# Attention and feed-forward pipeline: another order of the copies, row sums and output projection around the last unit of an iteration

## The chip, the cores and the metric

The kernel runs on one core of one Trainium2 chip, as one program. The metric is the device time of one execution in microseconds. Engines: TensorE (PE; its weight loads are PEld), VectorE (DVE), ScalarE (ACT), GpSimd (POOL), and SyncE (SP), which issues the transfers.

## What is computed

The input is `x` of 8 batches, 512 tokens, 128 channels, all in fp32. First comes one layer of causal attention with 16 heads of 8 and a LayerNorm; it fills the first 580 us and is not touched here. Then six layers follow, each of local attention and a gated feed-forward, and a last LayerNorm:

```python
for i in range(DEPTH):                                   # 6
    x = attn_layer(shift_tokens(x), Wqkv[i], ...) + x    # 16 heads of 64, windows of 32 tokens that look back one window
    x = ffn_layer(shift_tokens(x), ...) + x              # LayerNorm, a * gelu(gate), 341 inner channels
...
def attn_layer(x, Wqkv, qs, ksc, Wo):
    q, k, v = heads of x @ Wqkv
    q = l2norm(q) * qs; k = l2norm(k) * ksc              # then rotary with scales
    sim = q @ k^T * 8 within a window and the one before, masked
    return softmax(sim) @ v, heads joined, @ Wo
```

## The kernel before

An iteration is one batch in one layer, 48 in all. It has 8 units: the 2 halves of the heads (8 heads each) times 4 blocks of 128 tokens. Every engine runs a function `step(n)` for n = 0, 1, 2, ..., written out in full; each engine has its own fixed order within a step, and semaphores tie them together. The units are in a software pipeline. With m = n−1, m2 = n−2 and m3 = n−3, step n does this:

- TensorE: turns the probabilities `pr` of m3; projects Q and K, then V, of n; the scores of m2 (`kT` by `qT` into the bank `SB_`); the values of m3 (`pT` by windows of V, into `OB`); turns keys and queries (`qkr`) of m; turns the divided result `on` of m3. The keys and `pr` share one bank (`KB`), V and the queries another (`VB`).
- ScalarE: copies the turned `pr` out as `pT` (m3); copies Q and K to `raw` and squares them to `sq` (n); copies V to `vn` (n); `exp` of m2; writes the mask into `SB_` for the next scores; copies the keys to `kT` in two halves (m); copies the result to `oT` (m3); copies the queries to `qT` (m).
- VectorE: row maximum `mx` and subtraction `sm` (m2), division to `on` (m3), sums of squares `ss` (n), row sums `lsum` and reciprocal `rl` (m2), the rotation's cosine product and addition (n), the scaling to `qkr` (n).
- GpSimd: the rotation's sine product, and the power −0.5 of `ss` to `rn` (n). SyncE: the transfers of `vn` into the two window tensors, ten for most units.

Beside the units of an iteration run the output projection and the feed-forward of the iteration before, and the end of the feed-forward of the one before that. `feeds(n)` gives (f, v): iteration f is at its step v, 0 to 10, where v modulo 8 is the step's unit u. In each engine `ff(n, spot)` puts that work at fixed spots of the step. On TensorE spot 3 is behind V, spot 0 behind the values, spots 1 and 2 at the end of the step. `out(f, c)` is one of the 8 matmuls of the output projection (out 0 to out 7), summed in the bank `FB`; it reads `oT`, out 4 to 7 its second half. VectorE's spot 0 opens its step: there, at v = 4, it adds the projection to `stream` in two halves. Then come the LayerNorm by a centring matmul (`center`), a square (`fsq`), variance matmuls, `rn`'s like (`frs`, turned too) and `fxn`; gate and up matmuls, gelu, `fh`, and the down matmuls.

Waits that matter: the turn of `pr` waits for `exp` of its unit and for `kT` of the unit after it; scores wait for the mask and `qT`; the turn of `on` for VectorE; out 4 for all copies of `oT`. Only gelu and `exp` need tables of their own, so ScalarE loads a table twice in an iteration.

Of the kernel before, what the change touches and what calls it, by code (L numbers as in the profile page):

```python
# [23 lines left out]
ALU = mybir.AluOpType  # L24
ACT = mybir.ActivationFunctionType
# [5 lines left out]
P = 128  # L31
# [95 lines left out]
def build(nc, x, wq1_d, wk1_d, wv1_d, wqkv_d, qs_d, ks_d, wo_d, lng_d, lnb_d, w1_d, b1_d, w2_d, b2_d,  # L127
          rot_d, masks_d, ident_d, parts_d, out):
    with ExitStack() as ctx:
# [305 lines left out]
        def _(act):  # L435
# [80 lines left out]
            def step(n):  # L516
                l, b, it, u, hf, j = unit_of(n)
                m, m2, m3 = n - 1, n - 2, n - 3
                if 0 <= m3 < N:

                    act.wait_ge(pt_done, m3 + 1)
                    need(act, pv_done, m3)
                    nc.scalar.activation(pT[:].rearrange("p h t -> p (h t)"), KB, ACT.Copy).then_inc(pt_copied, 1)  # L523
                if n < N:

                    act.wait_ge(proj_done, n + 1)
                    need(act, sin_done, n)
                    need(act, cos_done, n)
                    nc.scalar.activation(raw.rearrange("p h d -> p (h d)"), QK.rearrange("p a n -> p (a n)"),  # L529
                                         ACT.Copy).then_inc(raw_done, 1)  # L530
                    need(act, red_done, n)
                    nc.scalar.activation(sq.rearrange("p h d -> p (h d)"), QK.rearrange("p a n -> p (a n)"),  # L532
                                         ACT.Square).then_inc(sq_done, 1)
                if n < N:

                    act.wait_ge(v_done, n + 1)
                    need(act, pv_done, n - 2)
                    nc.scalar.activation(vn[:, n % 3].rearrange("p r h d -> p (r h d)"), VB, ACT.Copy).then_inc(v_copied, 1)  # L538
                ff(n, 0)
                if 0 <= m2 < N:  # L540

                    act.wait_ge(sub_done, m2 + 1)
                    need(act, pt_done, m2)
                    need(act, sum_done, m2)
                    nc.scalar.activation(pr[:], sm[:], ACT.Exp).then_inc(exp_done, 1)
                if 0 < m < N:

                    act.wait_ge(sub_done, m)
                    first = 0 if m % NT else 2 * WIN
                    nc.scalar.activation(SB_.rearrange("p (h k) -> p h k", k=2 * WIN),  # L550
                                         masks[:, first:first + 2 * WIN].unsqueeze(1).broadcast_to([P, HH, 2 * WIN]),
                                         ACT.Copy).then_inc(mask_done, 1)
                if 0 <= m < N:

                    mj = m % NT
                    act.wait_ge(kt_done, m + 1)
                    need(act, s_done, m)
                    for r in range(2):
                        rows = slice(64 * r, 64 * r + 64)
                        nc.scalar.activation(kT[rows, :, r, PAD + mj * P:PAD + (mj + 1) * P],  # L560
                                             KB[rows, :].rearrange("p (h t) -> p h t", t=P), ACT.Copy).then_inc(kt_copied, 1)
                ff(n, 1)
                if 0 <= m3 < N:

                    it3, hf3, j3 = m3 // UNITS, m3 % UNITS // NT, m3 % NT
                    act.wait_ge(ot_done, m3 + 1)
                    need(act, y_half, 2 * it3 - 1 + hf3)
                    nc.scalar.activation(oT[:, hf3 * HP:(hf3 + 1) * HP, j3 * P:(j3 + 1) * P],  # L568
                                         OB.rearrange("p (h t) -> p h t", t=P), ACT.Copy).then_inc(ot_copied, 1)
                if 0 <= m < N:  # L570

                    act.wait_ge(qt_done, m + 1)
                    nc.scalar.activation(qT[:].rearrange("p h t -> p (h t)"), VB, ACT.Copy).then_inc(qt_copied, 1)  # L573
                ff(n, 2)

            def gelu(f, c, bank):
                m = FCH[c]
# [5 lines left out]
            def ff(n, spot):  # L583

                for f, v in feeds(n):
                    if (v, spot) == (4, 1):
                        act.wait_ge(dev_done, f + 1)
                        need(act, var_done, f)
                        nc.scalar.activation(fsq[:], F1, ACT.Square).then_inc(fsq_done, 1)
                        need(act, xn_done, f)  # L590
                        nc.scalar.activation(fd[:], F1, ACT.Identity, scale=lng[:, f // B:f // B + 1]).then_inc(fdg_done, 1)
                    if (v, spot) == (6, 2):
                        gelu(f, 0, FB)
                        gelu(f, 1, F1)
                    if (v, spot) == (7, 0):
                        gelu(f, 2, FB)

            for n in range(N + LAG):
# [16 lines left out]
        def _(dve):  # L615
# [125 lines left out]
            def step(n):  # L741
# [20 lines left out]
                if n < N:  # L762
# [1 line left out]
                    dve.wait_ge(sq_done, n + 1)  # L764
                    need(dve, clamp_done, n)
                    nc.vector.tensor_reduce(ss[:], sq, AX.X, ALU.add).then_inc(red_done, 1)  # L766
                if 0 <= m2 < N:

                    dve.wait_ge(exp_done, m2 + 1)
                    nc.vector.tensor_reduce(lsum[:], pr[:], AX.X, ALU.add).then_inc(sum_done, 1)  # L770
                    dve.wait_ge(sum_done, m2 + 1)
                    need(dve, o_done, m2)
                    nc.vector.reciprocal(rl[:], lsum[:]).then_inc(rl_done, 1)
                ff(n, 1)
                if n < N:

                    dve.wait_ge(raw_done, n + 1)
                    dve.wait_ge(tab_done, l + 1)
                    need(dve, norm_done, n)
                    nc.vector.tensor_tensor(qc.rearrange("p (a h) d -> p a h d", a=2),  # L780
                                            raw.rearrange("p (a h) d -> p a h d", a=2),
                                            tab[:, l % 2, 2 * j, :].rearrange("p (a o d) -> p a o d", a=2, o=1)
                                            .broadcast_to([P, 2, HH, D]),
                                            ALU.mult).then_inc(cos_done, 1)
                    dve.wait_ge(cos_done, n + 1)
                    dve.wait_ge(sin_done, n + 1)
                    nc.vector.tensor_tensor(qc.rearrange("p h (t f) -> p h t f", t=2),  # L787
                                            qc.rearrange("p h (t f) -> p h t f", t=2),
                                            qs_.rearrange("p h (t f) -> p h t f", t=2)[:, :, ::-1, :],
                                            ALU.add).then_inc(add_done, 1)  # L790
                ff(n, 2)
                if n < N:

                    dve.wait_ge(rn_done, n + 1)
                    dve.wait_ge(add_done, n + 1)
                    need(dve, qt_done, n)
                    nc.vector.tensor_tensor(qkr[:], qc, rn[:].unsqueeze(2).broadcast_to([P, 2 * HH, D]),  # L797
                                            ALU.mult).then_inc(norm_done, 1)

            def gated(f, c, bank):  # L800
                m = FCH[c]
# [79 lines left out]
        def _(pe):  # L881
# [164 lines left out]
            def step(n):  # L1046
                l, b, it, u, hf, j = unit_of(n)
                m, m2, m3 = n - 1, n - 2, n - 3
                if 0 <= m3 < N:

                    pe.wait_ge(exp_done, m3 + 1)
                    pe.wait_ge(kt_copied, 2 * min(m2 + 1, N))
                    for h in range(HP):
                        last = turn(KB[:, h * P:(h + 1) * P], pr[:, 2 * h:2 * h + 2, :].rearrange("p h d -> p (h d)"))
                    last.then_inc(pt_done, 1)
                if n < N:

                    if b == 0 and j == 0:
# [6 lines left out]
                    for i in range(2):  # L1065
# [5 lines left out]
                    wv = wqkv[:, 2 * INNER + hf * 512:2 * INNER + (hf + 1) * 512].rearrange("p (h r d) -> p r h d", r=2, d=D)  # L1071
                    nc.tensor.matmul(VB.rearrange("p (r h d) -> p r h d", r=2, d=D), stream[:, batch(b, at, P)], wv,  # L1072
                                     start=True, stop=True).then_inc(v_done, 1)
                ff(n, 3)
                if 0 <= m2 < N:

# [44 lines left out]
                ff(n, 1)  # L1121
                ff(n, 2)

            def gate(f, c, bank):
                m = FCH[c]
                nc.tensor.matmul(bank[0:m, :], w1[:, FF + c * P:FF + c * P + m], fxn[:], start=True, stop=True).then_inc(gate_done, 1)  # L1126
# [16 lines left out]
            def ff(n, spot):  # L1143

                for f, v in feeds(n):
# [13 lines left out]
                    if (v, spot) == (2, 2):  # L1159
                        if bb == 0:  # L1160
                            need(pe, ff_added, 2 * f)
                            pe.wait_ge(w1_in, l * 16 + 16)
                            for i in range(2):
                                for c in range(NF):
                                    m, at = FCH[c], i * FF + c * P
                                    last = nc.tensor.matmul(F1[0:m, i * NF + c:i * NF + c + 1], w1[:, at:at + m], lnb[:, l:l + 1],
                                                            start=True, stop=True)
                            last.then_inc(bias_done, 1)
                        pe.wait_ge(ot_copied, (f + 1) * UNITS)
                        out(f, 4)  # L1170
                    if v == 3 and spot < 3:
                        out(f, 5 + spot)
                    if (v, spot) == (4, 0):
                        pe.wait_ge(y_added, 2 * f + 2)
                        need(pe, ff_added, 2 * f)
                        if bb == 0:
# [80 lines left out]
```

## Time and profile before

| | |
|---|---|
| median of 3 runs | 4181.9 us (4180.99 to 4183.8) |
| the profiled execution | 4181.26 us, span 4179.4 us |
| mean granted clock of TensorE | 0.985 of full speed |
| busy in the span | PE 91%, DVE 84%, ACT 71%, POOL 54% |

The profiled execution's own time has 1.9 us around its span. Times in the rows further down count from the start of the span.
### The profile page before, as it was taken

How to read it: one execution, taken by the hardware profiler on the slowest of the kernel's cores; microseconds unless marked ns; L12 is line 12 of the kernel's file. 1: busy time of each engine (PE TensorE's matmuls, PEld its weight loads, DVE VectorE, ACT ScalarE, POOL GpSimd, SP SyncE). 2: the span in 40 equal slices, each digit the busy share in tenths (PEclk: the TensorE clock that was granted, in tenths of full speed). 3: DMA queues.
4: the chain of work that ended last, by engine and by line, in shares of the span. 5: the costliest groups of instructions: out<-in, count | busy, mean ns of one | idle time of the engine just before them, and what ended most of it. 6: DMA issues, size and time to landing. Idle time of an engine off the chain costs nothing.

```text
span 4179.4 us, 104655 instructions
## 1 busy us (share of the span) xinstructions
PE 3803.0 (91%) x39020; PEld 2307.4 (55%) x39020; DVE 3519.3 (84%) x4720; ACT 2965.8 (71%) x4841; POOL 2272.7 (54%) x1242
## 2 busy tenths in 40 slices
PE   6878769999999999999999999999999999999995
PEld 3434335555556555565555555555655555555553
DVE  5666659889889888889888898888898888889885
ACT  3444447777777777777777777777777777777773
POOL 1000046666666666666666666666666666666662
PEclk9999989999999999999999999999999999999997
DMA  2000002222222222222222322222222222222221
GB/s 64 3 5 3 3 23 60 58 57 57 64 71 63 56 59 57 73 67 56 58 57 56 80 60 57 58 56 68 72 58 57 56 58 76 64 56 57 57 56 35
DMA packets 282819, 224.92 MB, mean 54 GB/s; under 512 B 68342, under 2 KB 275828, under 8 KB 282356
## 3 DMA queue, kind: packets, MB, share of 16 engines
q1 hardware_dynamic: 282356, 218.70, 20.7%
q8 instruction: 297, 4.87, 0.5%
q14 instruction: 166, 1.36, 0.1%
HBM read 21.33 MB, written 2.10 MB: 6 GB/s over the span
## 4 chain that ended last, share of the span: by engine, by line
issue 35%; PE 26%; POOL 21%; DVE 11%; ACT 7%; POOLq 0%; ACTq 0%; DVEq 0%
POOL rn L415 11%; POOL heads_qk L404 9%; PE banks L1066 8%; PE banks L1087 5%; PE banks L883 4%; PE banks L1072 4%; ACT kT L560 3%; PE banks L1126 3%; DVE mx L748 2%; PE banks L1099 2%; DVE sm L752 2%; ACT banks L550 2%; DVE heads_qk L787 1%; DVE heads_qk L780 1%; DVE qkr L797 1%
## 5 line engine op out<-in xcount | busy, mean ns | idle before, releaser
L404 POOL TENSOR_TENSOR heads_qk<-heads_qk,tab 128x1024 f32<-128x1024 f32 x384 | 951.0, 2476 | 619.3 <-ACT heads_qk L529 619.0
L415 POOL TENSOR_TENSOR rn<-cl,neghalf 128x16 f32<-128x16 f32 x384 | 1126.6, 2934 | 32.0
L1066 PE MATMUL banks<-wqkv,stream 128*128 128x512 f32 x1536 | 729.1, 597 | 1.8 <-ACT stream L474 1.3
L529 ACT ACTIVATE heads_qk<-banks 128x1024 f32<-128x1024 f32 x384 | 394.5, 1027 | 316.4 <-PE banks L1066 312.2
L797 DVE TENSOR_TENSOR qkr<-heads_qk,rn 128x1024 f32<-128x1024 f32 x384 | 483.0, 1258 | 58.3 <-POOL rn L415 53.9
L787 DVE TENSOR_TENSOR heads_qk<-heads_qk 128x1024 f32<-128x1024 f32 x384 | 470.4, 1225 | 15.4 <-POOL heads_qk L404 2.3
L538 ACT ACTIVATE vn<-banks 128x512 f32<-128x512 f32 x384 | 229.5, 598 | 349.8 <-PE banks L1099 349.8
L883 PEld LDWEIGHTS banks<-ident,qkr 128*128 128x128 f32 x3072 | 354.7, 141 | 219.6 <-issue 185.5
L766 DVE TENSOR_REDUCE ss<-heads_qk 128x16 f32<-128x1024 f32 x384 | 464.4, 1209 | 8.0 <-ACT heads_qk L532 8.0
L780 DVE TENSOR_TENSOR heads_qk<-heads_qk,tab 128x1024 f32<-128x1024 f32 x384 | 466.3, 1214 | 0.8 <-issue 0.8
L748 DVE TENSOR_REDUCE mx<-banks 128x8 f32<-128x512 f32 x384 | 265.2, 691 | 234.3 <-PE banks L1087 231.3
L560 ACT ACTIVATE kT<-banks 64x512 f32<-64x512 f32 x768 | 448.1, 583 | 15.6 <-PE banks L883 6.2
L1087 PEld LDWEIGHTS banks<-kT,qT 128*32 128x32 f32 x12288 | 312.7, 110 | 257.2 <-issue 256.5
L883 PE MATMUL banks<-ident,qkr 128*128 128x128 f32 x3072 | 414.0, 275 | 20.2 <-ACT vn L538 10.6
L1087 PE MATMUL banks<-kT,qT 128*32 128x128 f32 x12288 | 415.9, 276 | 0.5 <-ACT qT L573 0.5
L1133 PE MATMUL banks<-oT,wo 128*128 128x512 f32 x768 | 391.1, 612 | 24.3 <-ACT oT L568 24.3
L1099 PE MATMUL banks<-qv,pT 128*32 128x128 f32 x6144 | 404.1, 273 | 0.7 <-ACT pT L523 0.7
L1099 PE MATMUL banks<-p_vwin,pT 128*32 128x128 f32 x6144 | 404.0, 273 | 0.0
L489 ACT ACTIVATE p_vwin<-banks 128x256 f32<-128x256 f32 (+3 forms) x512 | 199.6, 440 | 283.3 <-PE banks L953 280.4
L1072 PE MATMUL banks<-wqkv,stream 128*128 128x512 f32 x768 | 396.0, 597 | 0.0
L412 POOL TENSOR_SCALAR cl<-ss 128x16 f32<-128x16 f32 x384 | 97.5, 254 | 546.8 <-DVE ss L766 546.7
L532 ACT ACTIVATE heads_qk<-banks 128x1024 f32<-128x1024 f32 x384 | 394.2, 1027 | 0.0
(135 smaller groups left out, 7012.0 us busy)
## 6 DMA issues: line engine op xcount, KB each, us to landing
p_vwin<-vn SPq DMA_DIRECT2D x1536, 64.0 KB, 2.1
qv<-vn SPq DMA_DIRECT2D x768, 64.0 KB, 2.1
qv<-vn SPq DMA_DIRECT2D x1344, 32.0 KB, 1.9
wqkv<-in_L_ffn_Wqkv_dram SPq DMA_DIRECT2D x12, 768.0 KB, 5.2
wo<-in_L_ffn_Wo_dram SPq DMA_DIRECT2D x6, 512.0 KB, 4.3
xin<-in_L_attn_x_dram SPq DMA_DIRECT2D x8, 256.0 KB, 2.9
w<-in_L_ffn_W_dram SPq DMA_DIRECT2D x6, 341.0 KB, 3.8
out_dram<-y SPq DMA_DIRECT2D x4, 256.0 KB, 2.3
```

What stands on the lines that cost most here:

```text
L404: pool.tensor_tensor(qs_.rearrange("p (a h) d -> p a h d", a=2), raw.rearrange("p (a h) d -> p a h d", a=2), tab[:, l % 2, 2 * j + 1, :].r ...
L415: pool.tensor_tensor(rn[:], cl[:], neghalf[:], ALU.pow).then_inc(rn_done, 1)
L560: nc.scalar.activation(kT[rows, :, r, PAD + mj * P:PAD + (mj + 1) * P], KB[rows, :].rearrange("p (h t) -> p h t", t=P), ACT.Copy).then_inc ...
L766: nc.vector.tensor_reduce(ss[:], sq, AX.X, ALU.add).then_inc(red_done, 1)
L780: nc.vector.tensor_tensor(qc.rearrange("p (a h) d -> p a h d", a=2), raw.rearrange("p (a h) d -> p a h d", a=2), tab[:, l % 2, 2 * j, :].r ...
L787: nc.vector.tensor_tensor(qc.rearrange("p h (t f) -> p h t f", t=2), qc.rearrange("p h (t f) -> p h t f", t=2), qs_.rearrange("p h (t f) - ...
L797: nc.vector.tensor_tensor(qkr[:], qc, rn[:].unsqueeze(2).broadcast_to([P, 2 * HH, D]), ALU.mult).then_inc(norm_done, 1)
L883: return nc.tensor.transpose(dst, src, ident[:])
L1066: last = nc.tensor.matmul(QK[:, i, :], stream[:, batch(b, at, P)], wqkv[:, i * INNER + hf * 512:i * INNER + hf * 512 + 512], start=True, s ...
L1072: nc.tensor.matmul(VB.rearrange("p (r h d) -> p r h d", r=2, d=D), stream[:, batch(b, at, P)], wv, start=True, stop=True).then_inc(v_done, 1)
L1087: last = nc.tensor.matmul(SB_[32 * w:32 * w + 32, h * P:(h + 1) * P].rearrange("p (r k) -> p r k", r=2), qT[:, h, 32 * w:32 * w + 32], kT[ ...
L1099: last = nc.tensor.matmul(OB[32 * w:32 * w + 32, h * P:(h + 1) * P].rearrange("p (r d) -> p r d", r=2), pT[:, h, 32 * w:32 * w + 32], v[:, ...
```

## The change

No work is added or taken away; the order changes, and one wait is another.

- ScalarE: the mask is written last in a step, behind `qT`. In the last unit of an iteration (u = 7) the copies of keys and queries stand ahead of `exp`. `vn` waits for the transfers of the unit three before (which read the same buffer), where it waited for the values of that unit. The square `fsq` and the scaled copy `fd` of the feed-forward move from the middle of v = 4 to two places in v = 5: behind `pT`, and behind `sq`. The first two gelus stay at the end of v = 6, now behind the mask.
- VectorE: in u = 7 the row sums stand behind the rotation's addition instead of ahead of the cosine product.
- TensorE: in u = 0 the turn of `pr` stands behind V instead of opening the step. The matmuls of the output projection move: out 4 from the end of v = 2 to behind V in v = 3, and out 7 from the end of v = 3 to behind V in v = 4; out 5 and 6 stay in v = 3. The centring matmul moves from behind the values to the end of v = 4.

```diff
--- before.py
+++ after.py
@@ -516,11 +516,8 @@
...
                 m, m2, m3 = n - 1, n - 2, n - 3
-                if 0 <= m3 < N:
-                    act.wait_ge(pt_done, m3 + 1)
-                    need(act, pv_done, m3)
-                    nc.scalar.activation(pT[:].rearrange("p h t -> p (h t)"), KB, ACT.Copy).then_inc(pt_copied, 1)
+                probabilities(m3)
+                ff(n, 0)
                 if n < N:
...
@@ -528,21 +525,39 @@
...
                                          ACT.Copy).then_inc(raw_done, 1)
+                if n < N:
                     need(act, red_done, n)
...
                                          ACT.Square).then_inc(sq_done, 1)
+                ff(n, 1)
                 if n < N:
                     act.wait_ge(v_done, n + 1)
-                    need(act, pv_done, n - 2)
+                    if n >= 3:
+                        act.wait_ge(vwin_in[(n - 3) % 2], landed(n - 3))
                     nc.scalar.activation(vn[:, n % 3].rearrange("p r h d -> p (r h d)"), VB, ACT.Copy).then_inc(v_copied, 1)
-                ff(n, 0)
+                ff(n, 2)
+                if u == UNITS - 1:
+                    keys(m)
+                    queries(m)
                 if 0 <= m2 < N:
...
                     nc.scalar.activation(pr[:], sm[:], ACT.Exp).then_inc(exp_done, 1)
+                if u < UNITS - 1:
+                    keys(m)
+                if 0 <= m3 < N:
+                    it3, hf3, j3 = m3 // UNITS, m3 % UNITS // NT, m3 % NT
+                    act.wait_ge(ot_done, m3 + 1)
+                    need(act, y_half, 2 * it3 - 1 + hf3)
+                    nc.scalar.activation(oT[:, hf3 * HP:(hf3 + 1) * HP, j3 * P:(j3 + 1) * P],
+                                         OB.rearrange("p (h t) -> p h t", t=P), ACT.Copy).then_inc(ot_copied, 1)
+                if u < UNITS - 1:
+                    queries(m)
                 if 0 < m < N:
...
@@ -550,6 +565,16 @@
...
                                          ACT.Copy).then_inc(mask_done, 1)
+                ff(n, 3)
+            def probabilities(m3):
+                if 0 <= m3 < N:
+                    act.wait_ge(pt_done, m3 + 1)
+                    need(act, pv_done, m3)
+                    nc.scalar.activation(pT[:].rearrange("p h t -> p (h t)"), KB, ACT.Copy).then_inc(pt_copied, 1)
+            def keys(m):
                 if 0 <= m < N:
...
@@ -559,19 +584,12 @@
...
                                              KB[rows, :].rearrange("p (h t) -> p h t", t=P), ACT.Copy).then_inc(kt_copied, 1)
-                ff(n, 1)
-                if 0 <= m3 < N:
-                    it3, hf3, j3 = m3 // UNITS, m3 % UNITS // NT, m3 % NT
-                    act.wait_ge(ot_done, m3 + 1)
-                    need(act, y_half, 2 * it3 - 1 + hf3)
-                    nc.scalar.activation(oT[:, hf3 * HP:(hf3 + 1) * HP, j3 * P:(j3 + 1) * P],
-                                         OB.rearrange("p (h t) -> p h t", t=P), ACT.Copy).then_inc(ot_copied, 1)
+            def queries(m):
                 if 0 <= m < N:
...
                     nc.scalar.activation(qT[:].rearrange("p h t -> p (h t)"), VB, ACT.Copy).then_inc(qt_copied, 1)
-                ff(n, 2)
...
@@ -583,16 +601,17 @@
...
                 for f, v in feeds(n):
-                    if (v, spot) == (4, 1):
+                    if (v, spot) == (5, 0):
                         act.wait_ge(dev_done, f + 1)
...
                         nc.scalar.activation(fsq[:], F1, ACT.Square).then_inc(fsq_done, 1)
+                    if (v, spot) == (5, 1):
                         need(act, xn_done, f)
                         nc.scalar.activation(fd[:], F1, ACT.Identity, scale=lng[:, f // B:f // B + 1]).then_inc(fdg_done, 1)
-                    if (v, spot) == (6, 2):
+                    if (v, spot) == (6, 3):
                         gelu(f, 0, FB)
                         gelu(f, 1, F1)
-                    if (v, spot) == (7, 0):
+                    if (v, spot) == (7, 2):
                         gelu(f, 2, FB)
...
@@ -764,13 +783,8 @@
...
                     nc.vector.tensor_reduce(ss[:], sq, AX.X, ALU.add).then_inc(red_done, 1)
-                if 0 <= m2 < N:
-                    dve.wait_ge(exp_done, m2 + 1)
-                    nc.vector.tensor_reduce(lsum[:], pr[:], AX.X, ALU.add).then_inc(sum_done, 1)
-                    dve.wait_ge(sum_done, m2 + 1)
-                    need(dve, o_done, m2)
-                    nc.vector.reciprocal(rl[:], lsum[:]).then_inc(rl_done, 1)
+                if u < UNITS - 1:
+                    sums(m2)
                 ff(n, 1)
...
@@ -788,6 +802,8 @@
...
                                             ALU.add).then_inc(add_done, 1)
+                if u == UNITS - 1:
+                    sums(m2)
                 ff(n, 2)
...
@@ -796,6 +812,15 @@
...
                                             ALU.mult).then_inc(norm_done, 1)
+            def sums(m2):
+                if 0 <= m2 < N:
+                    dve.wait_ge(exp_done, m2 + 1)
+                    nc.vector.tensor_reduce(lsum[:], pr[:], AX.X, ALU.add).then_inc(sum_done, 1)
+                    dve.wait_ge(sum_done, m2 + 1)
+                    need(dve, o_done, m2)
+                    nc.vector.reciprocal(rl[:], lsum[:]).then_inc(rl_done, 1)
...
@@ -1046,13 +1071,8 @@
...
                 m, m2, m3 = n - 1, n - 2, n - 3
-                if 0 <= m3 < N:
-                    pe.wait_ge(exp_done, m3 + 1)
-                    pe.wait_ge(kt_copied, 2 * min(m2 + 1, N))
-                    for h in range(HP):
-                        last = turn(KB[:, h * P:(h + 1) * P], pr[:, 2 * h:2 * h + 2, :].rearrange("p h d -> p (h d)"))
-                    last.then_inc(pt_done, 1)
+                if u:
+                    turn_probabilities(m3)
                 if n < N:
...
@@ -1071,6 +1091,8 @@
...
                                      start=True, stop=True).then_inc(v_done, 1)
+                if u == 0:
+                    turn_probabilities(m3)
                 ff(n, 3)
...
@@ -1120,6 +1142,15 @@
...
                 ff(n, 2)
+            def turn_probabilities(m3):
+                if 0 <= m3 < N:
+                    pe.wait_ge(exp_done, m3 + 1)
+                    pe.wait_ge(kt_copied, 2 * min(m3 + 2, N))
+                    for h in range(HP):
+                        last = turn(KB[:, h * P:(h + 1) * P], pr[:, 2 * h:2 * h + 2, :].rearrange("p h d -> p (h d)"))
+                    last.then_inc(pt_done, 1)
...
@@ -1166,11 +1197,14 @@
...
                             last.then_inc(bias_done, 1)
+                    if (v, spot) == (3, 3):
                         pe.wait_ge(ot_copied, (f + 1) * UNITS)
                         out(f, 4)
-                    if v == 3 and spot < 3:
+                    if v == 3 and spot < 2:
                         out(f, 5 + spot)
-                    if (v, spot) == (4, 0):
+                    if (v, spot) == (4, 3):
+                        out(f, 7)
+                    if (v, spot) == (4, 1):
                         pe.wait_ge(y_added, 2 * f + 2)
...
```

**TensorE, last unit (u = 7) to the first.** The rows go from the turn of keys and queries in u7 to the scores of u0. Line 1130 (1161 in the changed kernel) is an up matmul; `pr` are the probabilities. Before:

```order
L883 MATMUL banks<-ident,qkr 128x128 x8
L883 MATMUL banks<-ident,on 128x128 x4
L1130 MATMUL banks<-fxn,w 128x512
L883 MATMUL banks<-ident,pr 128x128 x4
L1066 MATMUL banks<-wqkv,stream 128x512 x2
L1072 MATMUL banks<-wqkv,stream 128x512
L1087 MATMUL banks<-kT,qT 32x128 x16
```

The same stretch of TensorE in the changed kernel:

```order
L908 MATMUL banks<-ident,qkr 128x128 x8
L908 MATMUL banks<-ident,on 128x128 x4
L1161 MATMUL banks<-fxn,w 128x512
L1086 MATMUL banks<-wqkv,stream 128x512 x2
L1092 MATMUL banks<-wqkv,stream 128x512
L908 MATMUL banks<-ident,pr 128x128 x4
L1109 MATMUL banks<-kT,qT 32x128 x16
```

The turn of `pr` has moved behind the three projections; in the other seven steps it still opens the step.

**ScalarE, last unit.** The rows go from the last gelu of u7 (`fg`) to `pT`, which opens u0. Before:

```order
L581 ACTIVATE fg<-banks,be 85x512
L545 ACT_TABLE_LOAD
L545 ACTIVATE pr<-sm 128x512
L550 ACTIVATE banks<-masks 128x512
L560 ACTIVATE kT<-banks 64x4x128 x2
L568 ACTIVATE oT<-banks 128x4x128
L573 ACTIVATE qT<-banks 128x512
L523 ACTIVATE pT<-banks 128x512
```

ScalarE's same stretch in the changed kernel:

```order
L599 ACTIVATE fg<-banks,be 85x512
L585 ACTIVATE kT<-banks 64x4x128 x2
L592 ACTIVATE qT<-banks 128x512
L549 ACT_TABLE_LOAD
L549 ACTIVATE pr<-sm 128x512
L557 ACTIVATE oT<-banks 128x4x128
L565 ACTIVATE banks<-masks 128x512
L575 ACTIVATE pT<-banks 128x512
```

Keys and queries now stand ahead of the table load and `exp`, and the mask is last.

**TensorE, u3 to u4.** The rows go from the turn of keys and queries in u3 to the scores of u4; `oT,wo` is the output projection. Before:

```order
L883 MATMUL banks<-ident,qkr 128x128 x8
L883 MATMUL banks<-ident,on 128x128 x4
L1133 MATMUL banks<-oT,wo 128x512 x2
L883 MATMUL banks<-ident,pr 128x128 x4
L1066 MATMUL banks<-wqkv,stream 128x512 x2
L1072 MATMUL banks<-wqkv,stream 128x512
L1087 MATMUL banks<-kT,qT 32x128 x16
```

The same stretch of TensorE in the changed kernel:

```order
L908 MATMUL banks<-ident,qkr 128x128 x8
L908 MATMUL banks<-ident,on 128x128 x4
L1164 MATMUL banks<-oT,wo 128x512
L908 MATMUL banks<-ident,pr 128x128 x4
L1086 MATMUL banks<-wqkv,stream 128x512 x2
L1092 MATMUL banks<-wqkv,stream 128x512
L1164 MATMUL banks<-oT,wo 128x512
L1109 MATMUL banks<-kT,qT 32x128 x16
```

One of the two matmuls at the end of u3 (out 7) has moved behind V of u4, ahead of the scores; out 4 stands in the like place of u3.

## Rows read from the trace of the kernel before

**Rows 1.** The page: busy us (share) xinstructions by engine; DMA issues, median us to landing.

```profile
PE 3803.0 (91%) x39020; PEld 2307.4 (55%) x39020; DVE 3519.3 (84%) x4720; ACT 2965.8 (71%) x4841; POOL 2272.7 (54%) x1242
...
p_vwin<-vn SPq DMA_DIRECT2D x1536, 64.0 KB, 2.1
```

**Rows 2.** The list of waits: who <- whom: us in total, times, longest us.

```profile
ACT vn L538 <- PE banks L1099: 349.8, 381, 2.0
...
PE banks L883 <- ACT kT L560: 160.7, 149, 2.6
```

**Rows 3.** TensorE timeline, u4 to the opening of u5: start us, duration, line, [idle before <- releaser].

```profile
2004.92 0.60 PE L883 MATMUL banks<-ident,pr 128*128 128x128 f32 x4
2005.36 1.88 PE L1066 MATMUL banks<-wqkv,stream 128*128 128x512 f32 x4
2007.08 1.02 PE L1072 MATMUL banks<-wqkv,stream 128*128 128x512 f32 x2
2008.03 1.08 PE L1087 MATMUL banks<-kT,qT 128*32 128x128 f32 x32
...
2009.91 1.12 PE L1179 MATMUL banks<-stream,center 128*128 128x512 f32 x2
2010.87 1.04 PE L883 MATMUL banks<-ident,qkr 128*128 128x128 f32 x8
2011.75 0.60 PE L883 MATMUL banks<-ident,on 128*128 128x128 f32 x4
2013.14 0.63 PE L883 MATMUL banks<-ident,pr 128*128 128x128 f32 x4 [0.79 <-ACT kT L560]
```

**Rows 4.** TensorE timeline, single rows of u5 to the next u4.

```profile
2016.24 0.95 PE L1183 MATMUL banks<-mean_w,fsq 128*128 128x1 f32 x8
...
2019.86 0.66 PE L883 MATMUL banks<-ident,qkr 128*128 128x128 f32 x4 [0.19 <-ACT vn L538]
...
2022.12 0.63 PE L883 MATMUL banks<-ident,pr 128*128 128x128 f32 x4 [0.68 <-ACT kT L560]
...
2037.26 1.04 PE L883 MATMUL banks<-ident,qkr 128*128 128x128 f32 x8
...
2041.37 0.63 PE L883 MATMUL banks<-ident,pr 128*128 128x128 f32 x4 [1.77 <-ACT kT L560]
...
2068.20 1.12 PE L1133 MATMUL banks<-oT,wo 128*128 128x512 f32 x2 [0.58 <-ACT oT L568]
...
2078.14 0.60 PE L883 MATMUL banks<-ident,pr 128*128 128x128 f32 x4
```

**Rows 5.** VectorE timeline: u4 (three rows), u7 (`lsum`) and u0 (`mx`).

```profile
2007.86 0.68 DVE L822 TENSOR_TENSOR stream<-banks,stream 64x512 f32<-64x512 f32 x1
...
2009.30 0.69 DVE L748 TENSOR_REDUCE mx<-banks 128x8 f32<-128x512 f32 x1
...
2010.63 0.68 DVE L760 TENSOR_TENSOR on<-banks,rl 128x512 f32<-128x512 f32 x1
...
2039.64 0.69 DVE L770 TENSOR_REDUCE lsum<-pr 128x8 f32<-128x512 f32 x1 [0.93 <-ACT pr L545]
...
2045.65 0.69 DVE L748 TENSOR_REDUCE mx<-banks 128x8 f32<-128x512 f32 x1 [0.25 <-PE banks L1087]
```

**Rows 6.** ScalarE timeline: u4 (four rows), then u7.

```profile
2010.75 0.63 ACT L545 ACTIVATE pr<-sm 128x512 f32<-128x512 f32 x1
2011.29 0.58 ACT L550 ACTIVATE banks<-masks 128x512 f32<-128x512 f32 x1
2011.81 1.19 ACT L560 ACTIVATE kT<-banks 64x512 f32<-64x512 f32 x2
2013.02 0.60 ACT L589 ACTIVATE fsq<-banks 128x512 f32<-128x512 f32 x1
...
2037.68 1.28 ACT L545 ACT_TABLE_LOAD   x1
2038.97 0.63 ACT L545 ACTIVATE pr<-sm 128x512 f32<-128x512 f32 x1
```

## The prediction, made before the changed kernel was run

> **What bounds the kernel now.** I read the page first. TensorE is busy 91% of the span, VectorE 84%, ScalarE 71% [rows 1]: no engine has much slack, so what counts is who makes TensorE wait. The list of waits names it: 149 turns of the probabilities `pr` on TensorE wait for the copy of `kT` by ScalarE, 160.7 us in all [rows 2]. ScalarE's own largest wait, `vn` for the matmuls with the values (349.8 us), stands there too.
>
> Then I went through one iteration of TensorE in the timeline. I call its eight steps u0 to u7, after the unit whose projection they hold. The turn of `pr` opens each step; u4 opens at 2004.92 and the next u4 at 2078.14 [rows 3, 4], so an iteration takes 73.22 us. The work of u4, start to start, is: turn of `pr` 0.44, Q and K 1.72, V 0.95, scores and values 1.88 together, the centring matmul 0.96, turn of keys and queries 0.88, turn of `on` 0.44 [rows 3]. The turns last 0.60 but the next instruction starts after 0.44, so behind each I add 0.16 to the printed idle time. The five stops of an iteration are 0.79 (opening u5) [rows 3], 0.19 (queries in u5), 0.68 (opening u6), 1.77 (opening u0) and 0.58 (`oT` in u2) [rows 4]: 4.01 printed, 4.81 with five times 0.16. The rest, 68.4 us, is TensorE's own work. Because the stops are short and the kind of work is the same, I take that 68.4 as unchanged and count what becomes of the stops.
>
> **The change, part by part.**
>
> *Output projection.* out 4 leaves the end of u2, where it stood still for 0.58+0.16, and stands behind V in u3; the copy of `oT` is then long done (out 3, the turn of `pr`, Q/K and V lie between, over 3 us). Gain 0.74. out 7 stands behind V in u4, and there it has a price. VectorE's two adds to the stream open its step u4 and wait for out 7; they take 9.30−7.86 = 1.44 [rows 5], and `mx`, `sm` and `on` queue behind them; TensorE's turn of `on` waits for those. VectorE is now free for them 2.94 after the opening of u4 (2007.86−2004.92); out 4 ahead of the scores of u3 makes that about 3.7, an estimate. Out 7 is later still. From the opening: 0.44+1.72+0.95+0.96 puts the last issue of out 7 at 4.07, its result some 0.16 later and VectorE at about 4.2; `mx` at 5.67; `on`, which starts 10.63−9.30 = 1.33 later and lasts 0.68 [rows 5], ends at 7.68, so the turn of `on` can start at 7.74. TensorE is there at 4.07+1.88+0.88 = 6.83, or 6.80 since the matmul behind V overlaps it a little. New stop: 0.94. Then `on` 0.44 and the centring matmul 0.96, moved behind it, end at 9.14. The keys are not late: `exp` starts 1.45 behind `mx` and takes 0.54, then `kT` 1.19 and the signal 0.14 [rows 3, 6]: 5.67+1.45+0.54+1.19+0.14 = 8.99. So the stop of 0.95 that opens u5 goes, and 0.94 comes in u4: nothing gained there, and u4 grows.
>
> *Mask last, squares in gaps.* The copy of the mask, 11.81−11.29 = 0.52 [rows 6], leaves the path `exp`, mask, `kT`, turn of `pr`. In u5, from its opening: 0.44+1.72+0.95, 0.88 for the variance matmuls (they last 0.95 [rows 4] and the next starts a little before their end, as behind the turns), scores done 1.08 later at 5.07, `mx` 5.13, turn of `on` at 7.20, while TensorE is there at 3.99+1.88+0.88 = 6.75: stop 0.45. `exp` at 6.58, `kT` done and seen at 6.58+0.54+1.19+0.14 = 8.45 against TensorE free at 7.20+0.44+0.44 = 8.08: stop 0.37. Before, 0.35 and 0.84 stood there; u5 gives 0.37. The square `fsq` moves from behind `kT` [rows 6] to behind `pT` in u5. Its input, the centring matmul, ends with u4, and Q and K are there only 0.44+1.72 later; `pT` and the square, some 0.5 each, fit in between, so I cost the move at nothing. Without that cover `raw` would slip by 0.6, the length of the square.
>
> *`vn` no longer waits for the values.* ScalarE gains those 0.9 us a step [rows 2], but next in its queue is `exp`, which waits for `sm` at 1.45 behind `mx` in any case; so it is worth only the stop of the queries in u5, counted above. The new wait is on transfers that were issued three steps before and land in about 2.1 us [rows 1]; I cost it at nothing. The cover is some 20 us; past that, `vn`, and the queries behind it, would stand.
>
> *The last unit.* In u7 ScalarE now copies `kT` and `qT` before it loads the table for `exp`, VectorE takes the row sums behind the rotation, and in u0 TensorE turns `pr` behind V. The stop of 1.77+0.16 [rows 4] goes if `exp` is in time. The turn of keys and queries starts at 2037.26 [rows 4]; the keys are there at about 2037.92, then two `kT` 1.21 (13.02−11.81), `qT` about 0.5 like the mask's copy, the load 1.28 and `exp` 0.63 [rows 6] end at 2041.54. The work of u0 now starts at 2041.37−1.93 = 2039.44, and the turn of `pr` 1.72+0.95 = 2.67 later, at 2042.11: 0.43 to spare after the 0.14 for the signal. ScalarE reaches `raw` of u0 behind `pT`, about 3.8 behind the start of Q/K where it was 1.9, yet still 0.5 earlier on the clock than before. VectorE loses its stop of 0.93 before `lsum` [rows 5]. Its `mx` of u0 could start at 2045.65−0.25−0.93 = 2044.47, 5.03 into u0; `on` ends 2.01 later and is seen at 7.10, while TensorE is there at 2.67+0.44+1.88+0.96+0.88 = 6.83. New stop: 0.27.
>
> The page of the Trainium skill on "ScalarE: Activation LUTs", section What ACT_TABLE_LOAD costs, speaks against this part: a switch of tables is a load of about 1.28 us and then a drain of about 1.38. The load's row agrees, 1.28, but `exp` starts at 2038.97, 1.29 behind the load at 2037.68 [rows 6], so no drain stands there, and the row decides. With the drain, `exp` would miss the turn by up to 0.95, and the whole sum would stand near 4109.
>
> *u6 and u7.* TensorE does not stop there now. Being earlier, its gate matmuls meet `fxn` and the first gelu, which VectorE and ScalarE reach with little slack. My estimate is 0.37 for both; it lies between 0 (no stop in the trace) and 0.8 (the largest stop elsewhere with like causes).
>
> **The sum.** Stops before 4.81; after 0.27 + 0.94 + 0.45 + 0.37 + 0.37 = 2.40; gain 2.41 an iteration. 47 of the 48 iterations have feed-forward work of an earlier one beside them: 113 us. The first has none and hangs on the path scores, `mx`, `sm`, `exp`, mask, `kT`, turn of `pr`: seven times 0.52, 3.6 us. Together 117. The profiled execution took 4181.26 us (span 4179.4), the median is 4181.9: the same within 0.02%. Forecast 4065 us.
>
> **Bounds.** u4's stop could be 0 (as it is there now) or hold another half microsecond; u6 and u7 0 to 0.8; u0 up to 0.85 more, if the load cost its 1.28 [rows 6] twice. Low end: 0.94+0.37 more gain is 62 us, 4003. High end: 0.5+0.43+0.85 less is 84 us, 4149. Most unlikely all at once; the likeliest case alone has 4030 to 4100.
>
> **Rivals.**
> (a) *VectorE is the true bound, slower.* It is at 84% of the span [rows 1]; were its chain what sets the iteration, TensorE's lost stops would be worth nothing, and the wait of the adds for out 7 (half a microsecond, 4.2 against the 3.7 at which VectorE would be free) would come on top: 47 × 0.5 = 24, so 4206. For it: VectorE runs with few pauses. Against it: in u0 it stands 0.25 and before `lsum` 0.93 [rows 5], so it is still led by others. It decides when the pauses before `mx` are gone in every step. Chance 6%.
> (b) *`exp` of the last unit comes late.* Every microsecond beyond the 0.43 holds the turn of `pr`, then `pT`, then `raw` in u0: up to 47 us each; at 1.28 late, the load once more, 0.85 × 47 = 40, so 4105. For it: the load and both copies now stand ahead of `exp`. Against: the keys are turned before ScalarE comes to them. The drain of the Trainium skill's page would be such a case. Chance 9%.
> (c) *The stops only move.* Each freed wait returns at the turn of `on`, in u4, u5 and u0, with 1.2 more than I have in two of them; the change then does not do what it says: 4175 to 4190. Chance 4%.
> (d) *More than I count.* VectorE gets ahead and out 7 holds nothing, u6 and u7 do not stop: 4003 to 4030. Chance 11%.
> My forecast has the other 70%.
>
> **Range and chances.** 4025 to 4112 holds my case, (b) and the upper edge of (d), and leaves (a), (c) and most of (d) out. 0.2% (8.4 us) is about what a measurement of this kernel tells from no change: faster 0.90, within 0.04, slower 0.06.
>
> **What would show it.** In the profile after: the iteration at 70.8 us, u2 near 8.2 and u4 near 9.1; no stop at `oT`; the turn of `pr` in u0 without a stop; turns of `on` waiting for VectorE in u4 and u5, with VectorE's adds waiting for TensorE; the wait of `vn` gone and `exp` waiting for `sm` in its place; granted clock and number of table loads as before. I am wrong if the turn of `pr` in u0 still waits for `exp`, if VectorE has no pauses left, or if `vn` waits for a transfer.

## The result: 4059.1 us, 3% faster, and the profile after

| | before | changed |
|---|---|---|
| median | 4182.85 us (4 runs) | 4059.12 us (4055.73 to 4065.69, 4 runs) |
| ratio | | 0.9702, interval 0.9683 to 0.9721 |
| one iteration in steady state | 73.22 us | 70.38 us |
| mean granted clock of TensorE, profiled execution | 0.985 | 0.981 |

The page after, which answers to [rows 1]; its second line is the chain of work that ended last, followed back through what released each step, by engine:

```profile
PE 3803.4 (94%) x39020; PEld 2328.5 (57%) x39020; DVE 3516.5 (87%) x4720; ACT 2949.0 (73%) x4841; POOL 2339.6 (58%) x1242
...
issue 42%; POOL 34%; DVE 14%; PE 5%; ACT 4%; POOLq 0%; DVEq 0%; ACTq 0%
```

TensorE's busy time is the same to 0.4 us; the span around it is shorter. GpSimd's grew by 67 us, nearly all of it in the rotation's sine product, which takes 2.65 us on average and took 2.48. The same line of the chain, in the kernel before and in the fastest kernel of the experiments:

```profile
issue 35%; PE 26%; POOL 21%; DVE 11%; ACT 7%; POOLq 0%; ACTq 0%; DVEq 0%
```

```profile
issue 34%; POOL 23%; PE 21%; DVE 19%; ACT 2%; SPq 0%; POOLq 0%; DVEq 0%; DMA 0%; ACTq 0%
```

By this line alone GpSimd would seem to lead in the changed kernel. But the largest part is "issue", time in which the engine waited for nothing that the profile shows, and GpSimd is busy for 47.5 of the 70.4 us of an iteration; the experiments below shorten the iteration without touching GpSimd's order.

The list of waits after (who <- whom: us in total, times, longest), against [rows 2]:

```profile
ACT pr L549 <- DVE sm L771: 440.8, 336, 4.4
DVE mx L767 <- PE banks L1109: 150.1, 185, 3.1
PEld banks L1157 <- ACT fg L599: 50.6, 48, 1.1
PE banks L908 <- DVE on L779: 46.0, 108, 0.6
PE banks L908 <- ACT kT L585: 12.6, 53, 2.1
PE banks L1157 <- ACT fg L599: 11.0, 47, 0.2
```

Two of these waits stood in the list before as:

```profile
DVE mx L748 <- PE banks L1087: 231.3, 237, 2.7
PEld banks L1126 <- ACT fg L581: 30.7, 48, 0.6
```

The wait for `kT` fell from 160.7 us to 12.6. The wait of `vn` for the values is gone, and `exp` waits for `sm` in its place. New on TensorE's matmuls are the waits for `on` and for the gelu (`fg`, 11.0 us); its weight loads waited for the gelu before too. TensorE's timeline after, u2 to the next u2, against [rows 3, 4]:

```profile
2021.21 0.60 PE L908 MATMUL banks<-ident,pr 128*128 128x128 f32 x4
...
2031.49 1.02 PE L1092 MATMUL banks<-wqkv,stream 128*128 128x512 f32 x2
2032.35 1.02 PE L1164 MATMUL banks<-oT,wo 128*128 128x512 f32 x2
...
2038.32 0.60 PE L908 MATMUL banks<-ident,pr 128*128 128x128 f32 x4
...
2041.33 1.02 PE L1164 MATMUL banks<-oT,wo 128*128 128x512 f32 x2
...
2045.90 0.66 PE L908 MATMUL banks<-ident,on 128*128 128x128 f32 x4 [0.65 <-DVE on L779]
...
2047.26 0.60 PE L908 MATMUL banks<-ident,pr 128*128 128x128 f32 x4
...
2054.36 0.66 PE L908 MATMUL banks<-ident,on 128*128 128x128 f32 x4 [0.24 <-DVE on L779]
...
2055.62 0.63 PE L908 MATMUL banks<-ident,pr 128*128 128x128 f32 x4 [0.16 <-ACT kT L585]
...
2067.39 1.09 PE L1157 MATMUL banks<-fxn,w 128*85 128x512 f32 x2 [0.23 <-ACT fg L599]
...
2076.00 0.60 PE L908 MATMUL banks<-ident,pr 128*128 128x128 f32 x4
2076.70 1.08 PE L1109 MATMUL banks<-kT,qT 128*32 128x128 f32 x32
...
2091.59 0.60 PE L908 MATMUL banks<-ident,pr 128*128 128x128 f32 x4
```

From 2021.21 to 2091.59 is 70.38. The old stops in u0 and u2 are gone; out 4 (2032.35) and out 7 (2041.33) follow V without one. The stops left, with 0.16 added as before: u4 0.81, u5 0.40 and 0.32, u7 0.39. In u0 the turn of `pr` (2076.00) does not stop, but the scores start 0.70 behind it where 0.44 would do: 0.26. Step by step on TensorE, u2 got 1.71 shorter, u5 0.61 and u7 1.54; u4 got 0.72 longer, u0 0.21 and u6 0.10; u1 and u3 are as before. (Of the 1.71, 0.86 is out 4, which left u2; u4 now holds out 7, 0.86.) VectorE in u4 after, against [rows 5]:

```profile
2042.39 0.68 DVE L847 TENSOR_TENSOR stream<-banks,stream 64x512 f32<-64x512 f32 x1 [0.19 <-PE banks L1164]
...
2043.83 0.69 DVE L767 TENSOR_REDUCE mx<-banks 128x8 f32<-128x512 f32 x1
...
2045.16 0.68 DVE L779 TENSOR_TENSOR on<-banks,rl 128x512 f32<-128x512 f32 x1
```

ScalarE at the end of u7 after, against [rows 6]:

```profile
2073.74 1.28 ACT L549 ACT_TABLE_LOAD   x1
2075.03 0.63 ACT L549 ACTIVATE pr<-sm 128x512 f32<-128x512 f32 x1
...
2076.05 0.59 ACT L565 ACTIVATE banks<-masks 128x512 f32<-128x512 f32 x1
```

`exp` ends at 2075.66, 0.34 before the turn of `pr`; the mask ends at 2076.64, and the scores start right behind it.

### The profile page after: what moved, and what is told of

It is laid out like the page before. It is cut to its first block, busy times and chain, and to the rows that moved or that the text cites. A ratio compares the mean times of both kernels' runs of the same rounds, so it can differ in the third digit from the quotient of the medians.

```text
span 4063.9 us, 104655 instructions
## 1 busy us (share of the span) xinstructions
PE 3803.4 (94%) x39020; PEld 2328.5 (57%) x39020; DVE 3516.5 (87%) x4720; ACT 2949.0 (73%) x4841; POOL 2339.6 (58%) x1242
## 4 chain that ended last, share of the span: by engine, by line
issue 42%; POOL 34%; DVE 14%; PE 5%; ACT 4%; POOLq 0%; DVEq 0%; ACTq 0%
POOL rn L415 17%; POOL heads_qk L404 15%; DVE heads_qk L794 3%; DVE heads_qk L801 3%; DVE mx L767 2%; POOL cl L412 2%; DVE lsum L820 1%; PE banks L1109 1%; DVE on L779 1%; PE banks L1157 1%; DVE qkr L813 1%; DVE fh L830 1%; ACT kT L585 1%; DVE sm L771 1%; ACT fg L599 1%
## 5 line engine op out<-in xcount | busy, mean ns | idle before, releaser
L404 POOL TENSOR_TENSOR heads_qk<-heads_qk,tab 128x1024 f32<-128x1024 f32 x384 | 1016.2, 2646 | 427.2 <-ACT heads_qk L526 427.0
L549 ACT ACTIVATE pr<-sm 128x512 f32<-128x512 f32 x384 | 242.3, 631 | 441.3 <-DVE sm L771 440.8
L908 PE MATMUL banks<-ident,qkr 128*128 128x128 f32 x3072 | 405.2, 275 | 16.0 <-DVE qkr L813 16.0
L767 DVE TENSOR_REDUCE mx<-banks 128x8 f32<-128x512 f32 x384 | 264.8, 690 | 153.0 <-PE banks L1109 150.1
```

The lines of the kernel that those rows point to most:

```text
L404: pool.tensor_tensor(qs_.rearrange("p (a h) d -> p a h d", a=2), raw.rearrange("p (a h) d -> p a h d", a=2), tab[:, l % 2, 2 * j + 1, :].r ...
L908: return nc.tensor.transpose(dst, src, ident[:])
```

## The experiments

The theory is the prediction's: time is TensorE's own work plus its stops. Medians of the same kernel, measured beside different experiments, differ by up to 8 us (before: 4182.85 to 4191.2), so for small steps I also give the length of one iteration in steady state (start of `raw` to its start eight units on), which repeats within 0.03 us.

| kernel | median us | iteration us |
|---|---|---|
| changed | 4059.12 | 70.39 |
| last unit undone | 4087.24 | 71.23 |
| last unit alone | 4120.65 | 71.53 |
| mask early | 4094.20 | 71.10 |
| `vn` with its old wait | 4059.63 | 70.40 |
| out 7 back | 4047.55 | 70.10 |
| centring earlier | 4054.44 | 70.32 |
| mask in the gap | 4059.49 | 70.39 |
| gelu first | 4037.85 | 69.94 |
| out 7 back and gelu first | 4027.19 | 69.67 |

**The last unit undone, and alone.** First the changed kernel without that part:

```diff
-                if u == UNITS - 1:
-                    keys(m)
-                    queries(m)
...
-                if u < UNITS - 1:
-                    keys(m)
+                keys(m)
...
-                if u:
-                    turn_probabilities(m3)
+                turn_probabilities(m3)
```

and `sums(m2)` likewise always ahead of the rotation. 

> The changed kernel with its last unit as before: keys and queries behind exp, row sums ahead of the rotation, the turn of pr opening u0 too. Stop theory (time is TensorE's own work plus its stops, each part taking away its own): the turn of pr in u0 waits for kT again, about 1.0 us (1.9 less the 0.5 of the mask, which stays last, and some for the earlier vn), the small stop at the scores of u0 goes; an iteration gets 0.9 to 1.1 longer, so 4100 to 4112 us. Rival (the parts are simply additive, each worth what it took from the kernel before, here 1.66 an iteration): 4137. Rival (the last unit gains nothing, since VectorE leads): within 8 us of 4059.

The iteration is 0.84 longer. The stop is back as expected, in the timeline of TensorE:

```profile
2001.59 0.63 PE L900 MATMUL banks<-ident,pr 128*128 128x128 f32 x4 [0.88 <-ACT kT L580]
```

It costs 1.04, and u0, without its stop at the scores, is 0.21 shorter. The median is 28 us longer, less than the 41 to 53 expected and less than 0.84 × 47 = 39: without this part the second iteration takes 70.64 us where the changed kernel takes 75.58 (last section). Then the kernel before with nothing but this part:

```diff
+                if u == 0:
+                    turn_probabilities(m3)
```

behind V, with the order of u7 on ScalarE and VectorE as in the changed kernel. 

> The kernel before with the last unit's part alone: in u7 keys and queries ahead of the table load and exp, row sums behind the rotation, in u0 the turn of pr behind V; mask, vn, squares and output projection as before. Stop theory: the 1.93 of u0 goes and up to 0.3 comes at the turn of on, so 1.6 to 1.9 an iteration, 75 to 89 us, 4094 to 4108. Rival (VectorE's loop leads, so the stop only moves): less than half, above 4140. The page's drain behind a table load: the turn of pr in u0 would stop for about 0.9 and the time would be near 4145.

The iteration shrinks from 73.22 to 71.53: 1.69, inside what the theory gave for it. Of the median only 63 us came, against 75 or more; 1.69 × 47 would be 79. Two things account for most of the rest. Three of its four runs had a mean granted clock of 0.978 to 0.980, and the run that gave the median of the kernel before had 0.985; at like clock the gain is 70 to 72 us (4121.21 at 0.980 against 4191.63 at 0.980, 4110.27 at 0.983 against 4181.75 at 0.984). And the second iteration takes 76.97 us here and 72.30 before, for a cause told in the last section. Alone the part is worth 1.69, behind the others 0.84, so parts that shorten one wait must not be added up: the other parts alone had cut this stop from 1.93 to 1.04. That VectorE leads, the rival here, is refuted.

**The mask early.** In all steps it stands right behind `exp` again:

```diff
                     nc.scalar.activation(pr[:], sm[:], ACT.Exp).then_inc(exp_done, 1)
+                mask(m)
```

> The changed kernel with the mask written right behind exp again, in all steps. Stop theory: kT comes 0.52 later in u2, u4, u5 and u6, and the turn of pr that opens the next step has slack for little of it (0.3, 0.1, 0.0 and 0.1 by the profile after), so 1.2 to 1.6 an iteration: 4115 to 4135 us. By the prediction's sum the mask was worth only the 0.37 of u5: 4076. Rival (ScalarE is not waited for any more): 4059.

0.71 longer, 35 us: half of what I expected here. By steps u2, u4 and u5 lose 0.25, 0.44 and 0.53. But from u6 to u7 0.5 is gained: with the mask out of the end of u6, its table load and gelus start earlier, and the gate matmul in u7 no longer stops for the gelu. So the late mask has a price that neither estimate had, and it stands at the end of u6.

**`vn` with its old wait.**

```diff
-                    if n >= 3:
-                        act.wait_ge(vwin_in[(n - 3) % 2], landed(n - 3))
+                    need(act, pv_done, n - 2)
```

> The changed kernel with vn waiting for the values again, and not for the transfers. Stop theory: the queries in u4 and u5 are turned 0.3 to 0.4 later, but the turn of on right behind them waits for VectorE in both steps as long or longer (0.85 and 0.45), so nothing is lost: 4057 to 4062 us. Rival (the 0.35 of u5 that the prediction counted for it): 4075. Rival (it also delays exp and so kT): 4090 or more.

No difference. In the changed kernel no idle time stands before any of the 384 `vn`, so the wait for the transfers is not felt. With the old wait the queries stop for `vn` again in u4 and u5, and the stop at `on` shrinks by as much. The edit that removed ScalarE's largest wait is worth nothing here.

**out 7 back at the end of u3.**

```diff
-                    if v == 3 and spot < 2:
+                    if v == 3 and spot < 3:
                         out(f, 5 + spot)
-                    if (v, spot) == (4, 3):
-                        out(f, 7)
```

> The changed kernel with out 7 back at the end of u3 (out 4 stays behind V of u3, the centring matmul at the end of u4). Stop theory: u3 gets 0.86 longer; in u4 the two adds no longer wait, mx starts when the scores or the adds are done, about 4.5 into the step, and the stop at the turn of on falls from 0.85 to about 0.65, so u4 goes from 8.94 to about 7.85: 0.2 an iteration less, 4050 us (4045 to 4056). That would say that moving out 7 was no gain. Rival (out 7's later place is part of the gain): 4075 or more.

As expected: 11.6 us less. The stop at `on` in u4 is 0.37 for 0.65:

```profile
2033.74 0.66 PE L908 MATMUL banks<-ident,on 128*128 128x128 f32 x4 [0.37 <-DVE on L779]
```

**The centring matmul earlier.** It stands at spot 0 of v = 4 again instead of spot 1. 

> The changed kernel with the centring matmul ahead of the turn of the keys in u4, where it stood before; the squares stay in u5. Stop theory: the matmul fills the 0.85 for which TensorE stands at the turn of on, but the turn of pr that opens u5 then stands for kT (exp 1.45 behind mx, 0.54, 1.19, 0.14), about 0.7: u4 8.83 for 8.94, 4054 us (4050 to 4059). Rival (the stop at on is the price of out 7 and is filled without a new stop): 0.8 x 47, 4021.

The stop at `on` is gone, and the one for `kT` that opens u5 has come instead:

```profile
2034.44 0.63 PE L908 MATMUL banks<-ident,pr 128*128 128x128 f32 x4 [0.55 <-ACT kT L585]
```

**The mask of u7 in ScalarE's gap.** `mask(m)` stands ahead of `keys(m)` in u7. 

> The changed kernel with the mask of the last unit written ahead of kT, in the 0.62 in which ScalarE waits there; elsewhere last as it is. The profile after shows the scores of u0 stopping 0.26 for that mask. Stop theory: the stop moves on to the turn of on in u0, for which VectorE is ready only 0.0 before; nothing or at most 0.1 an iteration, 4054 to 4060 us. Rival (the mask alone holds u0): 0.26 x 47 = 12 us, 4047.

The iteration is unchanged. The scores now start 0.54 behind the turn of `pr` where 0.44 would do, and the turn of `on` 1.05 behind that of the keys where 0.88 would do; 0.10 and 0.17 are as much as the 0.26 before:

```profile
2076.91 0.60 PE L913 MATMUL banks<-ident,pr 128*128 128x128 f32 x4
2077.45 1.08 PE L1114 MATMUL banks<-kT,qT 128*32 128x128 f32 x32
...
2080.26 1.04 PE L913 MATMUL banks<-ident,qkr 128*128 128x128 f32 x8
2081.31 0.66 PE L913 MATMUL banks<-ident,on 128*128 128x128 f32 x4
```

Two stops stood one behind the other, and taking the first away uncovered the second.

**The gelus ahead of the mask in u6.** `ff(n, 3)` stands ahead of the mask. 

> The changed kernel with the table load and the first two gelus of u6 ahead of the mask instead of behind it. Stop theory: gelu is 0.52 earlier, the 0.39 for which the gate matmul behind V of u7 stands goes, and the mask is still written just before the scores of u7: 0.39 x 47 = 18 us, 4041 us (4036 to 4047). Rival (the mask becomes the stop there, or VectorE leads): 4055 to 4065.

21.3 us less, a little more than expected: the stop of the gate matmul in u7 is no longer in the timeline of an iteration, and the mask does not become a new one.

**Both gains together.** 

> Both edits that gained, together: out 7 back at the end of u3, and the first gelus of u6 ahead of the mask. Stop theory: they take away stops in different steps (u4 and u7) and add up, 11.6 and 21.3 us of the medians: 4026 us (4021 to 4032). Rival (VectorE or GpSimd leads by now): no better than 4037.85, the better of the two.

4027.19 us, ratio to before 0.9621 (0.9603 to 0.9638): 32 us below the changed kernel, as the sum of the two. This is the fastest version here. Two parts of the change had no experiment of their own: the move of the squares (`fsq`, `fd`) and that of out 4. For out 4 the rows show that the stop at `oT` is gone; what the squares' move is worth is not shown.

## Why the prediction was right, and where it was not

- *Time.* 4065 was forecast, 4059.1 measured; an iteration of 70.8 was forecast, 70.38 measured. The mechanism held: TensorE does the same work and stops less. The time agrees better than the parts by luck: an iteration gained 2.84 and not 2.41, and losses that I did not forecast, told below, took back some 10 us.
- *The stops.* Forecast 2.40 left in an iteration. Measured 2.18 by the rows above, and gate and `on` in u6 come about 0.1 late without an idle time being printed. u4 was forecast at 0.94 and has 0.81, u5 0.45 and 0.37 against 0.40 and 0.32, u6 and u7 0.37 against about 0.5.
- *u0.* Here the step failed: I had VectorE's `on` stop TensorE for 0.27. It is the scores, for the mask, for 0.26. The mask in the gap shows that VectorE is nearly as late, so the size came out right by luck, from the neighbouring cause. `exp` had 0.20 to spare (0.34 less the 0.14 of the signal) where I had 0.43.
- *VectorE's adds in u4.* They wait for out 7, but 0.19 and not half a microsecond: VectorE is free later than my 3.7. That out 7 has a price was right; putting it back gains.
- *The mask.* The 0.37 that I set down for u5 is the balance of that step's stops and not the price of the mask. By the forecast's own figures an early mask would cost 0.37 in u4 (0.52 less the 0.15 between 8.99 and 9.14) and 0.52 in u5; 0.44 and 0.53 were measured. What the sum left out is u2 (0.25) and the end of u6, where the late mask costs 0.5.
- *`vn`.* I counted the 0.35 of the queries in u5 as removed and the stop at `on` as new. The old stop would have been hidden under the new one, so `vn` gained nothing.
- *TensorE's own work.* Taken as unchanged at 68.4; it is about 68.1. Most of the difference lies in u5 (0.15) and u2 (0.11), which had stops before. A stop cost a little more than its idle time and 0.16: behind its stop out 4 held TensorE for 0.96 (2068.20 to 2069.16 before), and the output matmul that ends u3 in the changed kernel, without a stop, for 0.86 (2037.45 to 2038.32).
- *From the iteration to the whole.* 2.84 × 46 is 131 us, the medians differ by 124. In the changed kernel the iteration that carries the feed-forward of a later layer's first batch takes up to 71.9 and the next up to 70.8; before, 73.57 and 73.22. That gives back up to 1.6 five times, some 7 us. Most of it stands in u2 of such an iteration, 9.24 for 8.13, where twelve bias matmuls take 1.11; before, they filled the stop at `oT`, and out 4 behind them started without idle time (lines below, before and then after). The rest stands, in four of the five, in u7 and the u0 behind it (0.37 and 0.40), after a slow `qkr` (last section). I had the first iteration gain 3.6, 0.52 a step; its later steps did fall from 8.13 to 7.66. But the second iteration takes 75.58 for 72.30, which I did not forecast.

```profile
1260.73 1.25 PE L1166 MATMUL banks<-lnb,w 128*128 128x1 f32 x12
1261.84 1.10 PE L1133 MATMUL banks<-oT,wo 128*128 128x512 f32 x2
```

```profile
1250.86 1.25 PE L1197 MATMUL banks<-lnb,w 128*128 128x1 f32 x12
```

- *Rivals.* VectorE as the bound is refuted: it is busy for 65.1 of the 70.4 us of an iteration, its waits before `mx` fell from 231.3 to 150.1 us but are not gone, and orders changed on ScalarE and TensorE alone gained 32 us more. `exp` was in time: the load at 2073.74 lasts 1.28 and `exp` starts 1.29 behind it. The drain that the page of the Trainium skill on "ScalarE: Activation LUTs" (What ACT_TABLE_LOAD costs) puts behind a load shows in no run here. That the stops only move is refuted by the time; that they go altogether, by the 2.18 left.

## What to carry to other kernels

Count the stops of the busiest engine over one period, and for each stop you remove ask what would arrive next at that place; a stop that hides a second one gives nothing. Gains of parts that shorten the same wait overlap: one part alone gave 1.69 and the same part last 0.84. The largest wait in a list (349.8 us of `vn`) can be worth nothing, and a copy put last is still in front of something, here the gelus and the scores.

## What the hardware showed that I had not expected

Where the second iteration begins, ScalarE's `raw` of u1 starts 12.9 us behind that of u0 in the changed kernel and 8.5 before; with the last unit undone it is 8.6. VectorE and GpSimd after, at that place:

```profile
656.38 1.21 DVE L794 TENSOR_TENSOR heads_qk<-heads_qk,tab 128x1024 f32<-128x1024 f32 x1
657.63 1.23 DVE L801 TENSOR_TENSOR heads_qk<-heads_qk 128x1024 f32<-128x1024 f32 x1
...
661.67 3.36 DVE L813 TENSOR_TENSOR qkr<-heads_qk,rn 128x1024 f32<-128x1024 f32 x1 [1.99 <-POOL rn L415]
...
668.82 1.21 DVE L794 TENSOR_TENSOR heads_qk<-heads_qk,tab 128x1024 f32<-128x1024 f32 x1
```

```profile
656.55 1.15 POOL L412 TENSOR_SCALAR cl<-ss 128x16 f32<-128x16 f32 x1 [0.92 <-DVE ss L785]
657.78 3.85 POOL L415 TENSOR_TENSOR rn<-cl,neghalf 128x16 f32<-128x16 f32 x1
661.61 2.33 POOL L404 TENSOR_TENSOR heads_qk<-heads_qk,tab 128x1024 f32<-128x1024 f32 x1
...
668.50 2.93 POOL L415 TENSOR_TENSOR rn<-cl,neghalf 128x16 f32<-128x16 f32 x1
```

The rows up to 661.67 are of u7 of the first iteration, whose `qkr` TensorE turns in u0; those at 668.50 and 668.82 are of u0. The feed-forward's work does not yet stand behind `ss` in that u7, and in the changed kernel the row sums do not either: the rotation's product and addition on VectorE follow `ss` at once. `cl` then takes 1.15 for its usual 0.25, and `rn` 3.85 for 2.93. That makes `qkr` start 0.06 behind GpSimd's sine product, and it takes 3.36 for 1.23: longer by nearly the 2.33 of that product. That the order of the row sums starts this is argued from these rows; the kernel with the last unit undone also has the old places of the copies and of the turn of `pr`.

The page of the Trainium skill on "SBUF — State Buffer", section Summary: rules for kernel authors, has it that when a VectorE instruction with two inputs in SBUF meets a GpSimd instruction that reads SBUF, the second to issue is blocked until the first finishes. For `qkr`, and for `rn` at 657.78, the rows agree. For `rn` at 668.50 they do not: the product at 668.82 ran beside it in 1.21, and both had their usual length.

In the later iterations `fh` stands between `ss` and the product in u7, and `qkr` of u7 keeps its usual length. `qkr` of u6, which TensorE turns in u7, is long five times, each time while GpSimd makes a table of the rotation (`tab`), and in the kernel before it is too:

```profile
1289.76 3.38 DVE L813 TENSOR_TENSOR qkr<-heads_qk,rn 128x1024 f32<-128x1024 f32 x1 [0.17 <-POOL rn L415]
```

```profile
1289.70 2.36 POOL L388 TENSOR_TENSOR tab<-rot,qks 128x1024 f32<-128x1024 f32 x1
```

In the kernel before the stop that opened u0 hid this delay (u7 took 10.99 with it and without); in the changed kernel it goes with the 0.37 and 0.40 named above.
